# Two pieces of work moved in the engine queues of a feed-forward stage: the next group's quantization scalars, and the end of the second down projection

**Profiler page.** How to read it: one execution, slowest core, us unless ns; L and a number is a source line. 1 busy time by engine, 2 the same in 40 slices (tenths; PEclk the granted TensorE clock), 3 DMA queues, 4 the chain that set the end, 5 groups by cost and what they waited for, 6 DMA issues and landing times.

```text
span 8461.0 us, 119885 instructions; the slowest of 8 cores (8390.1 to 8461.0 us)
## 1 busy us (share of the span) xinstructions
PE 5504.1 (65%) x34146; PEld 2969.1 (35%) x34578; DVE 3723.9 (44%) x8559; ACT 2488.4 (29%) x3778; POOL 93.2 (1%) x184
## 2 busy tenths in 40 slices
PE   3656666666566665565476766767676767667676
PEld 2333443334333343333233333333333333333333
DVE  4555545555544545553333434333333333343333
ACT  0223423333223513333223222222223222322223
POOL 1000000000000000000000000000000000000000
PEclk9666576666666576665688888878788878888788
DMA  3111111111111111114522312222222212122221
GB/s 97 41 51 40 36 37 42 42 46 39 44 37 37 42 25 42 51 47 107 166 82 63 92 55 88 69 73 73 70 78 68 92 50 92 58 85 71 72 78 58
DMA packets 450183, 536.23 MB, mean 63 GB/s; under 512 B 112672, under 2 KB 374816, under 8 KB 448544
## 3 DMA queue, kind: packets, MB, share of 16 engines
q1 hardware_dynamic: 407552, 427.86, 16.8%
q0 software_dynamic: 18432, 33.56, 2.6%
q10 hardware_dynamic: 23584, 67.12, 2.1%
HBM read 486.54 MB, written 75.50 MB: 66 GB/s over the span
## 4 chain that ended last, share of the span: by engine, by line
PE 32%; DVE 10%; ACT 6%; issue 3%; DVEq 1%; another core or an unknown queue 0%; ACTq 0%; DMA 0%; SPq 0%
PE PA L1374 10%; PE PE L1163 6%; PE PF L1171 5%; DVE statsC L71 5%; PE PB L1171 5%; PE PB L1163 5%; ACT uh L71 3%; DVE junkV L71 2%; ACT hqT L71 1%; ACT d_sb L71 1%; DVE out_sb L71 1%; DVE xqT L71 1%; PE PD L1288 1%; ACT statsC L71 1%; PE PC L1288 1%
## 5 line engine op out<-in xcount | busy, mean ns | idle before, releaser
L1374 PE MATMUL PA<-wd_sb,hqT 128*128 128x512 bf16 x4000 | 1064.5, 418 | 10.7 <-ACT hqT L71 7.1
L1288 PE MATMUL PC<-I,uh 128*128 128x128 f16 x1024 | 112.9, 241 | 1000.8 <-ACT hqT L71 924.9
L71 ACT ACTIVATE Asb<-PC,cm 128x512 bf16<-128x512 f32 x608 | 417.7, 687 | 1138.7 <-PE PC L665 1126.9
L1374 PEld LDWEIGHTS PA<-wd_sb,hqT 128*128 128x128 bf16 x4096 | 422.3, 107 | 479.4 <-issue 184.6
L71 DVE SCALAR_TENSOR_TENSOR junkV<-d_sb 128x1024 bf16<-128x1024 bf16 x64 | 78.4, 1225 | 1109.2 <-ACT d_sb L71 1109.2
L1163 PE MATMUL PE<-wgsl,xqT 128*128 128x512 bf16 x1984 | 519.6, 406 | 48.1 <-DMA wd_sb<-wdTd 33.6
L704 PE MATMUL PE<-Vt,Asb 128*128 128x65 bf16 x1920 | 181.0, 235 | 530.4 <-DVE Asb L71 523.9
L1171 PE MATMUL PB<-wu_sb,xqT 128*128 128x512 bf16 x2016 | 496.3, 388 | 1.8
L1163 PE MATMUL PB<-wgsl,xqT 128*128 128x512 bf16 x1984 | 494.0, 387 | 3.7
L1171 PE MATMUL PF<-wu_sb,xqT 128*128 128x512 bf16 x2016 | 492.6, 389 | 1.8
L71 ACT ACTIVATE Asb<-PD,cm 128x512 bf16<-128x512 f32 x608 | 417.7, 687 | 251.0 <-PE PD L665 221.9
(11 more groups left out here) (187 smaller groups left out, 8201.9 us busy)
## 6 DMA issues: line engine op xcount, KB each, us to landing
wgsl<-wgTd SPq DMA_DIRECT2D x256, 1024.0 KB, 5.4
wld<-wg SPq DMA_DIRECT2D x64, 512.0 KB, 4.2
wld<-wu SPq DMA_DIRECT2D x64, 512.0 KB, 4.2
wld<-wd SPq DMA_DIRECT2D x64, 512.0 KB, 4.8
y<-out_sb ACTq DMA_DIRECT2D x64, 512.0 KB, 2.6
xt<-x POOLq DMA_DIRECT2D x64, 256.0 KB, 5.1
xr<-x POOLq DMA_DIRECT2D x64, 256.0 KB, 4.4
x1d<-x1sl ACTq DMA_DIRECT2D x64, 256.0 KB, 2.0
```

The lines of the kernel that those rows point to most:

```text
L71: instr = real(*a, **k)
L1288: last = self.e.matmul(ps[:, 128 * j:128 * (j + 1)], h.uh[:, 128 * icj:128 * (icj + 1)], h.I16[:], start=True, stop=True)
L1374: last = self.e.matmul(h.psum[pooldown][:, 512 * half:512 * (half + 1)], h.hqT[sl2][:, 128 * j:128 * (j + 1)], h.wd_sb[:, 1024 * icj + 512 ...
```

**Starting point.**

| | before |
|---|---|
| median of 2 runs | 8463.97 us (8415.98 to 8511.96) |
| the profiled execution | 8462.89 us |
| its span on the slowest core | 8461.0 us |
| spans of the 8 cores | 8390.1 to 8461.0 us |
| mean granted TensorE clock of the cores | 0.751 to 0.755 |
| PE busy | 5504.1 us (65%) |
| DVE busy | 3723.9 us (44%) |
| ACT busy | 2488.4 us (29%) |

**Computes.**

```python
def _act_quant(x):
    scale = 127.0 / clip(max(abs(x), axis=-1), 1e-05)
    return clip(round(x * scale), -128.0, 127.0) / scale

def ffn(x):                       # w_*: ternary, with one scale each
    a = _act_quant(layernorm(x))
    g = silu(a @ w_gate.T) * (a @ w_up.T)      # 1024 -> 4096
    return _act_quant(g) @ w_down.T            # 4096 -> 1024

x = x + layernorm(ffn(layernorm(x)))
```

**Change tried.**

`b_quant_chain_b` of the next group is called after the first `bdown_body` instead of ahead of it. The end of the second `bdown_body`, its last two portions of down matmuls and its epilogue, is put into a function; for all groups but the last it is emitted in the next group's last gate/up block, between that block's two tiles and after `bdown_head_s` of the first tile.

```diff
+        self._tail = None
         for sg in range(NSG):
             hold = {}
 
             def _head0():
                 kvh = self.bdown_head_v(sg, 0)
                 hold["k0"] = self.bdown_head_s(sg, 0, kvh)
+                self.down_tail()
...
+            self.bdown_body(sg, 0, SGT * sg, hold["k0"], headfn=_head1)
             if sg + 1 < NSG:
                 self.b_quant_chain_b(sg + 1)
-            self.bdown_body(sg, 0, SGT * sg, hold["k0"], headfn=_head1)
-            self.bdown_body(sg, 1, SGT * sg + 1, hold["k1"])
+            self.bdown_body(sg, 1, SGT * sg + 1, hold["k1"],
+                            defer=(sg + 1 < NSG))
             if sg + 1 < NSG:
                 self.b_quant_transpose(sg + 1)
...
-    def bdown_body(self, sg, i, t_, ksu, headfn=None):
+    def bdown_body(self, sg, i, t_, ksu, headfn=None, defer=False):
...
         if headfn is not None:
             headfn()
+        if defer:
+            self._tail = (trrec, kfD, sg, i, t_)
+            return
+        self.down_tail_emit(trrec, kfD, sg, i, t_)
+
+    def down_tail(self):
+        if self._tail is None:
+            return
+        trrec, kfD, sg, i, t_ = self._tail
+        self._tail = None
+        self.down_tail_emit(trrec, kfD, sg, i, t_)
+
+    def down_tail_emit(self, trrec, kfD, sg, i, t_):
+        h = self.h
+        st = h.statsC[i]
+        x1slot = (sg % 2) * 2 + i
+        pooldown = "PA"
         for icg in range(6, 8):
             self.emit_down(trrec[icg], icg, kfD, pooldown)
```

**After the run.** Change in run time: -6.4%.

| | before | after |
|---|---|---|
| median | 8454.99 us (10 runs) | 7874.04 us (11 runs) |
| ratio | | 0.9362, 95% interval 0.932 to 0.9403 |
| PE busy on the slowest core | 5504.1 us (65%) | 5607.9 us (70%); in the full change run again 5425.9 us (69%) |
| ACT busy | 2488.4 us (29%) | 2568.4 us (32%) |
| table loads on ScalarE | 66 | 128 |

The change makes the kernel 6.4% faster. The ratio is of the fast runs, the medians are of all, and the profiled execution after, 8009.54 us, is a slow one, with TensorE's clock lower on some cores for part of the time and a longer PE busy time for it.

What follows compares the result with a forecast made beforehand. TensorE's feed-forward gaps, the largest set by ScalarE's in-order queue, were taken as the bound. Gains of 13.1 and 6.6 us less about 2.5 gave 17.2 us a group, 533 us over 31 groups: 7950 us, between 7800 and 8140.

Steps and rivals of the forecast that it cites:

- most of the gain comes from the moved Ln and Exp: Feed-forward half: of 17.2 us a group, most was to come from moving the next group's Ln and Exp.
- The deferred epilogue's price: Ahead of the first down projection: ScalarE reaches the epilogue at 5953.17 us, TensorE resumes at 5964.8 instead of 5973.64.
- The gap between the two down projections: Between a group's two down projections: grows by a table load and the moved Ln and Exp, about 2.5 us.
- The wait at the group's end: TensorE's wait for xqT: shrinks from 7.3 to about 0.7 us without VectorE's epilogue ahead, 6.6 us more won.
- mainly moves a gap of its own size: Feed-forward groups: the deferral was to shift a gap of its own size, most gain coming from moved Ln and Exp.
- the sum: Feed-forward half: gains less the grown gap, 17.2 us a group, over 31 groups 533 us.
- 13.1 us won: Ahead of the first down projection: TensorE resumes 8.8 us earlier, with the 16 deferred matmuls, 4.3 us, already done.
- a shorter pause that spares slow matmuls: TensorE behind its pauses: a shorter pause may spare some slow matmuls; no size given.
- The rival: TensorE's clock falls as pauses go; 45 ns more per wide matmul eats all 17.2 us; within 2% has 0.05.

**Why the prediction was right.**

The prediction was 7950 us, from 7800 to 8140; the change measured 7874.04 us against 8454.99, a ratio of 0.9362.

**The main cause: ScalarE stood at the head of its queue for work that nobody needed yet.** Before, the next group's Ln and Exp came in ScalarE's queue ahead of the first down projection's evictions, and waited there for VectorE's statistics, 11.01 us for one tile and then 5.29 us for the other; TensorE waited 21.8 us for the first eviction. With these entries and the scales behind them moved, and nothing else, the kernel took 7970.06 us against 8418.5 (0.9447), and TensorE's waits fell from 38.7 to 23.3 us a group. With VectorE's scales moved alone it took 8393.43 us, and the waits stayed at 38.7 us. That most of the gain comes from the moved Ln and Exp, as forecast, holds: 13.8 of 17.1 us a group.

**The deferred epilogue's price was right.** It was forecast that the chain d_sb, statistics, table load, Ln and Exp, output, table load, gate eviction, hqT, which takes the place of the removed stand, would let TensorE go on 11.6 us after ScalarE reaches d_sb (5953.17 to 5964.8). It was 11.5 us (5388.24 to 5399.77), with both table loads where they were expected. The Trainium skill, "ScalarE: Activation LUTs", section "Table sets: the hidden batching unit", advises to batch calls by table set, since a switch of set costs a load. The rows agree: an Ln amid Silu blocks raised the loads from 66 to 128, at 1283 ns each. It is the deferral that costs them: with it alone there were 128, with the scalars moved alone 66.

**The gap between the two down projections was right.** TensorE's wait there was forecast to grow by 2.5 us; it went from 7.8 to 10.4 us, by the 1.28 us load and 1.4 us for the four moved activations.

**The wait at the group's end was right.** TensorE's wait for xqT, once VectorE has no epilogue ahead of it, was forecast to fall from 7.3 to 0.7 us; it fell from 7.31 to 0.93 us, while the short one for the second tile went from 0.21 to 0.41 us.

**The sentence that failed is that the deferral "mainly moves a gap of its own size".** For waits it holds: 23.7 us a group with the deferral, 23.3 without. For time it doesn't. The full change took 7888.2 us where the moved scalars alone took 7970.06, and the group 116.1 us instead of 119.4. The term that the sum put at nothing is TensorE's clock behind its pauses: its first wide matmuls run at the lower level, 1.2 GHz, 427 ns apart (8 in 3.62 us), and only then at the upper, 2.4 GHz, 216 ns apart (8 in 1.89 us). With the scalars moved alone a group starts after a 7.31 us wait, and its first 16 gate and up matmuls take 5.9 us (medians of 31 groups, here and below). With the deferral added it starts after 0.93 us, and they take 3.5 us; 26 of 31 groups start at the upper level. The first 16 matmuls of the two down projections, with the transposes among them, gain 0.6 and 0.3 us (from 6.3 to 5.7, and from 5.5 to 5.2). Together that is 3.4 us, about the 3.3 us of the group. The Trainium skill, "TensorE: Matmul & The Clock Gate", section "What's actually happening", says that the clock's default is the lower level and that activity releases it. The rows agree: the granted clock reads 0.50 late in a 30.98 us wait of TensorE (5520 to 5543), 0.52 over the first 4 us of work behind it (5544 to 5548) and 1.00 after that (5549 to 5560). Deferral alone, on the old order, gave almost nothing (8371.36 us, 0.7% less, and a group of 133.0 against 133.2 us), because there its epilogue was added to the stand and TensorE waited 30.98 us. So the two parts are not additive: 13.8 us a group for the first, 0.2 for the second, 17.1 for both.

**The sum was right in part by luck: two misses cancel.** Forecast were 17.2 us a group, all of it from waits; measured 17.1. But the waits fell by about 15 us only. At the first down projection the forecast was 13.1 us won. The group that it was worked out from ran its matmuls 262 ns apart, and such groups bear it out: 23.5 us of waits before (1.70 for uh and 21.82 for hqT), 10.5 us after. Most groups run at 216 ns, where TensorE is done with its earlier work sooner and waits longer: 24.0 us before, 12.1 after, 11.9 won. The clock made up for most of it: the three openings of a group (the first 16 matmuls behind each of its pauses) together took 14.3 us with the full change against 15.5 before. The prediction had named this, a shorter pause that spares slow matmuls, but given it no price.

**The rival came true at a small size with one part alone, and not with both.** The rival was that TensorE's clock would fall as pauses go, and eat the whole gain. With the scalars moved alone the waits fell by 15.4 us a group, but the three openings took 17.7 us instead of 15.5, so slow matmuls ate 2.2 us. With the deferral added they took 14.3. The mean granted clock, 0.85 before and 0.90 after over 2800 us on undisturbed cores, can't decide this, since it counts the pauses too.

**What to carry to other kernels.**

Look in an engine's in-order queue for the entry at its head, not for the busiest engine: ScalarE was busy 29% and set the pace, because it waited for the next group's data while this group's evictions stood behind. Place look-ahead work behind the work that the bottleneck needs now, at a point where its inputs are already there; and price moved work with the table loads that its new neighbours cause. Of two orders with equal waits, the one with fewer pauses on TensorE can be the faster, since each pause of some us may be followed by slow matmuls: compare the matmuls' times behind the pauses, not the waits alone.

**What the runs showed that was not expected.**

How long TensorE stays at the lower clock level does not follow the length of the pause. After a 30.98 us wait 8 down matmuls took 3.59 us and the next 8 were at full pace; after 2.45 and 3.12 us, with eight transposes between them, it was 3.62 and then 2.67 us. The same 7.31 us wait at a group's start was followed by 16 matmuls in 4.5 us before, as in this group of core 3,

```profile
5343.10 0.59 PE L1111 MATMUL PC<-I,uact 128*128 128x128 f16 x4 [7.31 <-DVE xqT L71]
...
5344.44 2.94 PE L1163 MATMUL PE<-wgsl,xqT 128*128 128x512 bf16 x8
5347.22 1.89 PE L1171 MATMUL PF<-wu_sb,xqT 128*128 128x512 bf16 x8
```

and in 5.9 us with the scalars moved alone (both medians of 31 groups). Why is left open; no run was made for it.
